# A four-stage transformer block: chunk plan in the first stage, rotary tables ahead of other loads, third-stage loads issued in the second

### Which function is being tuned?

```python
x = x + tanh(g_xattn[0]) * L0_xattn(layernorm(x), ctx, key_mask, Wq, Wk, Wv, Wo)      # 16 heads of 8
x = x + tanh(g_ffn[0])   * L0_ffn(layernorm(x), wqkv, q_scale, k_scale, wo, ...)      # 2 layers, 8 heads of 64, window 64
x = x + tanh(g_xattn[1]) * L1_xattn(layernorm(x), ctx, gamma, beta, Wq, Wkv, Wo, bo, full_mask)  # 16 heads of 64
x = x + tanh(g_ffn[1])   * L1_ffn(layernorm(x), Wg, bg, W1, W2, W3)                   # 8 experts, top 2

def rotary_xpos(q, k):                        # second stage; q, k are l2norm(...) * q_scale / k_scale
    q = q * cos * scale + rotate_half(q) * sin * scale
    k = k * cos / scale + rotate_half(k) * sin / scale

def L1_xattn(x, context, ...):                # third stage
    xn = (x - mu) * rsqrt(var + 1e-5) * ln_gamma + ln_beta
    q = xn @ Wq
    k, v = split(context @ Wkv)
    dots = where(mask, q k^T / 8, -inf)       # mask: 1024 x 6404
    return softmax(dots) v @ Wo + bo
```

### What does the change do?

1. `plan_chunks` is called in stage A: TensorE sums the counts with one extra matmul, in the first half of head groups 1, 2 and 3 after the fourth of the 17 turns, into row 0 of the idle half of `acc`, and waits until VectorE has copied the first of them. VectorE does the plan behind the second tail. Its one-hot table of 52x52 is made in six pieces of at most 9 rows, in a buffer of 512 columns. The loop of TensorE over turns is split in two for this.
2. In stage B the rotary tables, the scales and the gate arrive on a semaphore of their own (`tab_loaded`), and the other five loads on `first_loaded`, which VectorE awaits only after the tables are made.
3. The context, the query weights, gamma, beta, bias and the transposed key weights of stage C are loaded into buffers of their own, by issues that stand in stage B's queue behind that stage's weights (3.6 MB).

```diff
+PLAN = dict(total=(2, CHUNKS), turns=(1, CHUNKS // 2), whole=(1, CHUNKS // 2), odd=(0, 1),
+            last=(1, CHUNKS - 1), part=(0, CHUNKS // 2 - 1), masked=(2, CHUNKS))
+PLAN_ROWS = HALF // CHUNKS
+def plan_chunks(dve, order, met, rows, sizes, room, iota, todo, plan):
+    seen_at, whole_at, zeros, whole_sum, part_sum, place = (rows[:, n, :] for n in range(6))
+    order(dve.tensor_scalar(whole_at, met, float(P * TOK), None, ALU.is_equal))
+    order(dve.tensor_scalar(seen_at, met, 1.0, None, ALU.min))
+    order(dve.tensor_tensor(seen_at, seen_at, whole_at, ALU.subtract))
+    order(dve.memset(zeros, 0.0))
+    order(dve.tensor_tensor_scan(whole_sum, whole_at, zeros, 0.0, ALU.add, ALU.add))
+    order(dve.tensor_tensor_scan(part_sum, seen_at, zeros, 0.0, ALU.add, ALU.add))
+    order(dve.tensor_scalar(place, part_sum, whole_sum[:, CHUNKS - 1:CHUNKS], None, ALU.add))
+    order(dve.tensor_copy(sizes[:, 0:1], place[:, CHUNKS - 1:CHUNKS]))
+    order(dve.tensor_tensor(place, place, seen_at, ALU.mult))
+    order(dve.tensor_tensor(seen_at, whole_sum, whole_at, ALU.mult))
+    order(dve.tensor_tensor(place, place, seen_at, ALU.add))
+    for r in range(0, CHUNKS, PLAN_ROWS):
+        n = min(PLAN_ROWS, CHUNKS - r)
+        sq = [1, n, CHUNKS]
+        hot = room[:, 0:n * CHUNKS].rearrange("o (c k) -> o c k", k=CHUNKS)
+        order(dve.tensor_tensor(hot, place.unsqueeze(1).to_broadcast(sq), iota[:, 0, r:r + n].unsqueeze(2).to_broadcast(sq), ALU.is_equal))
+        order(dve.tensor_tensor(hot, hot, iota[:, 1:2, :].to_broadcast(sq), ALU.mult))
+        order(dve.reduce_sum(zeros[:, r:r + n], hot, AX))
+    order(dve.tensor_scalar(todo[:, 0:CHUNKS], zeros, float(CHUNKS - 1), None, ALU.add))
+    order(dve.tensor_scalar(sizes[:, 0:1], sizes[:, 0:1], 2.0, None, ALU.max))
+    for n, size in ((1, sizes[:, 0:1]), (2, whole_sum[:, CHUNKS - 1:CHUNKS])):
+        order(dve.tensor_scalar(zeros[:, 0:CHUNKS // 2], iota[:, 0, 1::2], size, None, ALU.is_le))
+        order(dve.reduce_sum(sizes[:, n:n + 1], zeros[:, 0:CHUNKS // 2], AX))
+    order(dve.tensor_scalar(sizes[:, 2:3], sizes[:, 2:3], 1.0, None, ALU.max))
+    order(dve.scalar_tensor_tensor(sizes[:, 3:4], sizes[:, 1:2], -2.0, sizes[:, 0:1], ALU.mult, ALU.add))
+    order(dve.tensor_copy(plan[:, 0:4], sizes[:, 0:4]))
+    order(dve.tensor_scalar(plan[:, 4:5], sizes[:, 0:1], -1.0, None, ALU.add))
+    order(dve.tensor_tensor(plan[:, 5:6], sizes[:, 1:2], sizes[:, 2:3], ALU.subtract))
+    order(dve.scalar_tensor_tensor(sizes[:, 4:5], sizes[:, 2:3], -2.0, sizes[:, 0:1], ALU.mult, ALU.add))
+    order(dve.tensor_scalar(plan[:, 6:7], sizes[:, 4:5], 2.0, None, ALU.add))
...
+        iota = sb("iota", [1, 2, CHUNKS])
+        plan_rows = sb("plan_rows", [1, 7, CHUNKS])
+        sizes = sb("sizes", [1, 8])
...
+            sp.dma_start(iota[:, :, :].rearrange("o a c -> o (a c)"), d["iota"].rearrange("(o n) -> o n", o=1)).then_inc(iota_loaded, 16)
...
                 count_seen()
             tail(1, 1)
+            planning = Order(dve, plan_own)
+            dve.wait_ge(iota_loaded, 16)
+            dve.wait_ge(count_done, 1)
+            planning(dve.tensor_copy(plan_rows[:, 6, :], acc[0:1, 1, 0:CHUNKS]))
+            dve.sem_inc(met_read, 1)
+            plan_chunks(dve, planning, plan_rows[:, 6, :], plan_rows, sizes, rden[0:1, :], iota, d["todo"], d["plan"])
...
                 for half in range(2):
                     u = g * 2 + half
                     turn(g, half, 0, (u, half), first=True)
-                    with pe.Fori(1, TURNS - 1) as i:
+                    if half == 0:
+                        with pe.Fori(1, 4) as i:
+                            turn(g, half, i, (u, half))
+                        with pe.If(g > 0):
+                            pe.wait_ge(tail_done, g * 2 + 2)
+                            pe.wait_ge(fmask_read, 4)
+                            pe.matmul(acc[0:1, 1, 0:CHUNKS], ones[:, 0:1], d["seen"][:, :], start=True, stop=True, skip_group_check=True).then_inc(count_done, 1)
+                            pe.wait_ge(met_read, 1)
+                    with pe.Fori(4 if half == 0 else 1, TURNS - 1) as i:
                         turn(g, half, i, (u, half))
                     turn(g, half, TURNS - 1, (u + 1, 1 - half))
...
-    sq = [1, CHUNKS, CHUNKS]
-    order(dve.tensor_tensor(hot, place.unsqueeze(1).to_broadcast(sq), iota[:, 0, :].unsqueeze(2).to_broadcast(sq), ALU.is_equal))
-    order(dve.tensor_tensor(hot, hot, iota[:, 1:2, :].to_broadcast(sq), ALU.mult))
-    order(dve.reduce_sum(zeros, hot, AX))
-    order(dve.tensor_scalar(todo[:, 0:CHUNKS], zeros, float(CHUNKS - 1), None, ALU.add))
...
-        NFIRST = 4 + 2 * LAYERS + 6
+        NTAB = 4 + 2 * LAYERS + 1
+        NFIRST = 5
...
-            sp.dma_start(iota[:, :, :].rearrange("o a c -> o (a c)"), d["iota"].rearrange("(o n) -> o n", o=1)).then_inc(iota_loaded, 16)
             n = 0
             for i in range(4):
-                n += load(rot[:, i], d["rot"][i].rearrange("(t p) f -> p t f", p=P), first_loaded)
+                n += load(rot[:, i], d["rot"][i].rearrange("(t p) f -> p t f", p=P), tab_loaded)
             for l in range(LAYERS):
-                n += load(qk_scale[:, 0, l], d["q_scale"][l].partition_broadcast(P), first_loaded)
-                n += load(qk_scale[:, 1, l], d["k_scale"][l].partition_broadcast(P), first_loaded)
+                n += load(qk_scale[:, 0, l], d["q_scale"][l].partition_broadcast(P), tab_loaded)
+                n += load(qk_scale[:, 1, l], d["k_scale"][l].partition_broadcast(P), tab_loaded)
+            n += load(gate[:, :], d["gate"].partition_broadcast(P), tab_loaded)
+            assert n == NTAB, n
+            n = 0
             n += load(keep[:, :], d["keep"].partition_broadcast(P), first_loaded)
-            n += load(gate[:, :], d["gate"].partition_broadcast(P), first_loaded)
             n += load(shift[:, :], d["shift"], first_loaded)
             n += load(carry[:, :], d["carry"], first_loaded)
...
             assert n == NLOAD, n
+            d["ahead"](sp)
             sp.wait_ge(zeroed, 1)
...
-            act.wait_ge(first_loaded, 16 * NFIRST)
+            act.wait_ge(tab_loaded, 16 * NTAB)
             act.activation(tgate[:, :], gate[:, :], ACT.Tanh).then_inc(gate_ready, 1)
...
-            dve.wait_ge(iota_loaded, 16)
-            dve.wait_ge(count_done, 1)
-            hot = tab[0:1].rearrange("o a b c f -> o (a b c f)")[:, 0:CHUNKS * CHUNKS].rearrange("o (c k) -> o c k", k=CHUNKS)
-            plan_chunks(dve, order, psX[0:1, 0:CHUNKS], rows, sizes, hot, iota, d["todo"], d["plan"])
-            dve.wait_ge(first_loaded, 16 * NFIRST)
+            dve.wait_ge(tab_loaded, 16 * NTAB)
             for l in range(LAYERS):
...
             order(dve.memset(xt[:, :], 0.0))
             dve.wait_ge(zeroed, 1)
+            dve.wait_ge(first_loaded, 16 * NFIRST)
...
-            pe.wait_ge(ones_ready, 1)
-            pe.matmul(psX[0:1, 0:CHUNKS], ones[:, 0:1], d["seen"][:, :], start=True, stop=True).then_inc(count_done, 1)
             pe.wait_ge(first_loaded, 16 * NFIRST)
             pe.wait_ge(zeroed, 1)
...
         @block.sync
         def _(sp):
-            sp.dma_start(ctxT[:, :], d["ctxT"]).then_inc(ctx_loaded, 16)
-            sp.dma_start(wq[:, :], d["wq"]).then_inc(wq_loaded, 16)
-            for i, n in enumerate(("gamma", "beta", "bo")):
-                sp.dma_start(gb[:, i, :], d[n].partition_broadcast(P)).then_inc(wq_loaded, 16)
-            sp.dma_start(wkT[:, :, :], d["wkT"].rearrange("(c p) n -> p c n", p=P)).then_inc(wq_loaded, 16)
             sp.dma_start(gate[:, :], d["gate"].partition_broadcast(P)).then_inc(loaded, 16)
             sp.dma_start(wk[:, :], d["wk"]).then_inc(loaded, 16)
             sp.dma_start(wv[:, :], d["wv"]).then_inc(loaded, 16)
...
             if stage == "B":
+                ctxT = ctx.enter_context(nc.sbuf_tensor("ctxT", [CDIM, PADDED], F32))
+                wq = ctx.enter_context(nc.sbuf_tensor("wq", [P, TOK], F32))
+                wkT = ctx.enter_context(nc.sbuf_tensor("wkT", [P, PAIRS, CDIM], F32))
+                gb = ctx.enter_context(nc.sbuf_tensor("gb", [P, 3, DIM], F32))
+                ctx_loaded = ctx.enter_context(nc.semaphore("ctx_loaded"))
+                wq_loaded = ctx.enter_context(nc.semaphore("wq_loaded"))
+                def ahead(sp):
+                    sp.dma_start(ctxT[:, :], t["ctxT"]).then_inc(ctx_loaded, 16)
+                    sp.dma_start(wq[:, :], t["c_wq"]).then_inc(wq_loaded, 16)
+                    for i, n in enumerate(("c_gamma", "c_beta", "c_bo")):
+                        sp.dma_start(gb[:, i, :], t[n].partition_broadcast(P)).then_inc(wq_loaded, 16)
+                    sp.dma_start(wkT[:, :, :], t["c_wkT"].rearrange("(c p) n -> p c n", p=P)).then_inc(wq_loaded, 16)
                 local_transformer(nc, "b_", x, ident, dict(
                     wqkv=t["b_wqkv"], wo=t["b_wo"], w1=t["b_w1"], w2=t["b_w2"], b1=t["b_b1"], b2=t["b_b2"], lg=t["b_lg"],
```

(21 more changed lines are left out.)

### Where does the old version spend its time?

How to read it: one execution, slowest core, us unless ns; L and a number is a source line. 1 busy time by engine, 2 the same in 40 slices (tenths; PEclk the granted TensorE clock), 3 DMA queues, 4 the chain that set the end, 5 groups by cost and what they waited for, 6 DMA issues and landing times. The chain is left out here.

```text
span 2060.5 us, 34471 instructions
## 1 busy us (share of the span) xinstructions
PE 1721.3 (84%) x9988; PEld 619.5 (30%) x10028; DVE 861.0 (42%) x1053; ACT 1265.5 (61%) x1526; POOL 509.8 (25%) x1062
## 2 busy tenths in 40 slices
PE   6899999999999999247656664599999999957997
PEld 3311111111111111025444443333333333343343
DVE  5305610100101010657767674366666666743323
ACT  4799999999999999135555453444444444401221
POOL 2333333333333333011111110333233344300000
PEclk9999999999999999567877786799999999978999
DMA  6661252000000000400000002600000000011110
GB/s 173 108 128 53 31 68 33 0 0 0 0 0 0 0 0 0 113 16 11 16 11 11 11 11 50 181 0 0 0 0 0 0 0 0 0 32 47 51 58 28
DMA packets 50865, 63.98 MB, mean 31 GB/s; under 512 B 11168, under 2 KB 41994, under 8 KB 49762
## 3 DMA queue, kind: packets, MB, share of 16 engines
q1 hardware_dynamic: 50818, 63.43, 13.3%
HBM read 50.98 MB, written 6.67 MB: 28 GB/s over the span
## 5 line engine op out<-in xcount | busy, mean ns | idle before, releaser
L400 ACT ACTIVATE a_probs<-a_psS 128x1536 f32<-128x1536 f32 x544 | 735.4, 1458 | 20.9 <-PE a_psS L639 19.7
L647 PE MATMUL a_acc<-a_probs,a_VS 128*32 128x512 f32 x3264 | 436.0, 606 | 0.0
L639 PE MATMUL a_psS<-a_QT,a_KT 64*128 64x512 bf16 x1638 | 327.6, 385 | 30.8 <-ACT a_probs L400 27.5
L1809 DVE TENSOR_TENSOR c_ring<-c_ring 128x1024 f32<-128x1024 f32 x160 | 235.4, 1502 | 114.1 <-ACT c_ring L1696 114.1
L516 DVE COPY a_accS<-a_acc 128x512 f32<-128x512 f32 x8 | 5.5, 692 | 642.3 <-PE a_acc L647 642.3
L1696 ACT ACTIVATE c_ring<-c_psS 128x1024 f32<-128x1024 f32 x176 | 179.8, 1021 | 91.5 <-PE c_psS L1914 54.0
L326 POOL COPY a_VS<-a_V 128x36 f32 x408 | 89.4, 219 | 438.0 <-PE a_acc L647 438.0
L639 PEld LDWEIGHTS a_psS<-a_QT,a_KT 64*128 64x128 bf16 x1638 | 60.4, 93 | 436.1 <-ACT a_probs L400 190.7
L1908 PE MATMUL c_psS<-c_QP,c_KT 64*128 64x512 f32 x712 | 189.9, 633 | 0.4 <-issue 0.4
L1953 PE MATMUL c_acc<-c_ring,c_VS 128*64 128x512 f32 x704 | 172.2, 606 | 2.2 <-ACT c_ring L1696 2.2
L322 POOL COPY a_KT<-a_K 128x256 bf16 x408 | 153.3, 403 | 60.8 <-PE a_psS L639 57.6
(11 more groups left out here) (336 smaller groups left out, 2084.0 us busy)
## 6 DMA issues: line engine op xcount, KB each, us to landing
a_K<-a_k_parts SPq DMA_DIRECT2D x36, 208.0 KB
a_K<-in_full_mask SPq DMA_DIRECT2D x4, 1664.0 KB, 13.6
c_mask<-in_full_mask SPq DMA_DIRECT2D x1, 6656.0 KB, 29.1
d_w<-in_d_w SPq DMA_DIRECT2D x24, 256.0 KB, 3.5
a_k_parts<-a_K SPq DMA_DIRECT2D x11, 384.0 KB, 2.7
b_vs<-b_v SPq DMA_DIRECT2D x32, 128.0 KB, 2.3
d_wb<-d_wscratch SPq DMA_DIRECT2D x8, 512.0 KB, 5.2
a_K<-a_tail SPq DMA_DIRECT2D x6, 416.0 KB
```

The lines of the kernel that those rows point to most:

```text
L400: act.activation(probs[:, k, :], psS[k % 2][:, :], ACT.Exp).then_inc(exps, 1)
L639: last = pe.matmul(psS[k % 2][:, r * HALF:(r + 1) * HALF], KT[rows, c, j // 2, :], QT[rows, half, j // 2, :], start=True, stop=True)
L647: last = pe.matmul(acc[SLOT * j:SLOT * (j + 1), half, :], VS[:, c, SLOT * j:SLOT * (j + 1)], probs[:, b // 3, b % 3 * HALF:(b % 3 + 1) * H ...
L1809: dve.tensor_tensor(dsum[:, :, cols], dsum[:, :, cols], probs[:, s, :, cols], ALU.add).then_inc(summed, 1)
```

### How fast was the old version?

| | |
|---|---|
| time, median of 3 runs | 2061.25 us (2061.22 to 2061.62) |
| the profiled execution's own time | 2062.32 us |
| its span in the profile | 2060.5 us |
| mean granted TensorE clock | 0.918 |
| busy: PE, ACT, DVE, POOL | 1721.3, 1265.5, 861.0, 509.8 us |
| stage A ends, stage B starts | about 840 and 845 us from the span's start |
| stage B ends, stage C starts | about 1276 us |
| stage D starts | about 1838 us |

### What happened to the run time?

The edit saved 1.1% of the run time.

The changed kernel took 2038.15 us (median of 4 executions, 2035.57 to 2040.28) against 2061.27 us before (2061.22 to 2061.62). The ratio is 0.9887, 95% interval 0.987 to 0.9904: about 23 us less. Four more executions of the same kernel on another occasion gave 2039.91 us against 2061.03 us, ratio 0.9897, interval 0.988 to 0.9913: about 21 us less. Over all 8 executions of after and 30 of before the medians are 2039.8 and 2061.3 us, 21.5 us apart.

What follows compares the result with a forecast made beforehand. The prediction took the path to run through two stage starts where TensorE stands idle, VectorE holding the second's and awaiting loads at the third's. 2061.25 - 10.8 - 10.7 + 1 = 2040.8 us; predicted 2041 us, range 2038 to 2046.5 us.

Steps and rivals of the forecast that it cites:

- the plan's 14.2 us give 10.8 us, the rest becomes a wait for the band: Second stage's start: without the plan, tables end near 861 us; first tile waits for the band until about 862.5 us.
- 10.7 us at the third stage's start: Third stage's start: VectorE's 10.69 us wait for the last query-side load goes; all behind it moves up 10.7 us.
- 1 us in the first stage: First stage: three extra matmuls, the wait for VectorE's copy and the split loop interrupt TensorE, costing 1 us in all.
- feared loss of 9 us at each visit: First stage: each TensorE interruption costs 9 us through lost lead and lower clock, 27 us in all; slower, chance 0.02.
- the early loads delay nothing: Second stage: the 3.6 MB of early loads run beside the first two tiles and delay nothing needed soon.
- the sum of 2040.8 us: Whole kernel: 2061.25 us before, less 10.8 and 10.7 us at two stage starts, plus 1 us in the first stage.

### Why the prediction came close and its range was too tight

The prediction was 2041 us with a range of 2038 to 2046.5 us; the kernel took 2038.15 us, and by the ratio to the kernel before 0.9887 x 2061.25 = 2037.96 us: on the lower end of the range and just under it.

**The main cause of the gain** is the end of two idle times of TensorE at stage starts. At the start of the second stage, two things bounded the first tile: VectorE's plan of 14.2 us with the rotary tables of 6.8 us behind it, and the last of the first loads. With both the plan moved and the tables made ahead of that load, the first tile came 11.5 us sooner and the kernel took 2050.76 instead of 2061.03 us. With the plan moved alone it took 2057.35 us, since VectorE then waited 8.86 us for that load before it could begin the tables; with the tables ahead alone it took 2061.86 us against 2061.75 us. At the start of the third stage, the loads issued a stage ahead removed a wait of 10.7 us of VectorE; alone they brought 2050.55 us against the same 2061.03 us. The two gains, 10.3 and 10.5 us, add to 20.8 us, and the whole change brought 21.1 us against the same executions of the kernel before.

**The step "the plan's 14.2 us give 10.8 us, the rest becomes a wait for the band"** was right in its mechanism and mis-sized. The trace after shows a wait of 1.27 us for the band, but the first tile came at 861.7, not 862.5 us: the band landed about 1 us sooner, its issue having moved up from 854.03 to 852.99 us. Before and after:

```profile
854.03 0.47 SPq L891 DMA_DIRECT2D b_band<-in_band  x1
```

```profile
852.99 0.47 SPq L911 DMA_DIRECT2D b_band<-in_band  x1
```

The stage started 0.2 us sooner, and the small load of `iota` no longer stood ahead. Counted from the stage's start, the gain is 11.5 instead of 10.8 us.

**The step "10.7 us at the third stage's start"** was right for the wait. It left out 0.5 us: VectorE's add of beta took 1.73 us before, because GpSimd's cast of the key weights was released by the same load and ran beside it, and takes 1.22 us now. With the loads put back to the third stage the add took 1.73 us again. The cast was 1.87 us long beside it and 0.82 us by itself. The Trainium skill's "SBUF — State Buffer", section "Who interferes with whom", says that VectorE and GpSimd share a port pair under an exclusive lock, and that a VectorE instruction with two SBUF inputs contends for it with a GpSimd instruction that reads SBUF; by the page the one that issues second is blocked for the other's whole instruction. The trace agrees to within 0.14 us: the cast was issued at 1294.47 us, 0.04 us behind VectorE's multiply by gamma that lasted until 1295.66 us, and ended at 1296.34 us, 0.68 us behind the multiply, where it takes 0.82 us by itself; the add, issued at 1295.69 us, then ended at 1297.42 us, 1.08 us behind the cast, where it takes 1.22 us by itself.

**The step "1 us in the first stage"** was close, with 1.5 us measured: the first visit of TensorE to the count left ScalarE without scores for 0.97 us, the other two visits cost under 0.1 us each, and the main loop grew by 1.2 us in all (656.06 to 657.25 us between the first and the last tail). The way to the second stage grew by another 0.3 us (15.86 to 16.15 us), which the prediction did not have. The feared loss of 9 us at each visit did not come; the granted clock stayed at 1.00 there.

**The step "the early loads delay nothing"** was right: the first three tiles took 53.4 us with them, and 53.8 us in a kernel without them, at the same granted clock of 0.69.

The terms that the traces show sum to -11.5 - 10.7 - 0.5 + 1.2 + 0.3 = -21.2 us, or 2040.1 us, and 8 executions of the changed kernel have a median of 2039.8 us.

**The steps that failed** are two sizes, not the mechanism. First, the gain at the second stage's start was put at 10.8 us and measured 11.5 us, and that at the third stage's start was put at 10.7 us and measured 11.2 us; with 1.5 instead of 1 us lost in the first stage, the sum of 2040.8 us stood 0.7 us too high. Second, and larger, the sum took 2061.25 us as a fixed point and put the difference between executions of one kernel at nothing; the three executions known then agreed within 0.4 us. Thirty executions of the kernel before lay between 2059.6 and 2063.9 us, and eight of the changed kernel between 2035.6 and 2041.0 us. The 2038.15 us of the first four stand 1.9 us under the 2040.1 us of the terms, and the 2039.91 us of four more executions of the same kernel do not: on which side of the range's end the time fell was chance.

Two traces of the unaltered changed kernel show where this difference comes from: 1.7 us at the start of the first stage and 2.2 us in the first three tiles of the second, where the same 162 matmuls were busy 24.8 us at a granted clock of 0.69 or 27.1 us at 0.65. Two traces of the kernel before show the same step there, 53.9 or 55.7 us. The first trace after the change had the lucky side of both, and the first trace of before the unlucky one, which makes 4.0 of the 4.9 us by which the distance of the two traces, 26.4 us, exceeds that of the medians, 21.5 us.

**Left open**: the first head pair of the third stage took 65.7 to 66.1 us in three traces of kernels without the plan's move or the early loads, and 64.3 to 64.4 us in all five with one of them or both. In the three the granted clock was still at 0.50 in a stretch of 5 us in which it was 0.72 in the kernel with the plan moved alone. The end of that stage, from DVE's last copy of `c_acc` on, took 32.2 to 32.7 against 31.9 us. The kernel with the plan moved alone and the one with the early loads alone both show the 1.5 us, and a second trace of the kernel before did not, which speaks against plain chance; neither part has an instruction of its own in that stretch, but the buffers of the third stage's context and weights are allocated in the second stage in all five. Whether it is chance, or comes with that layout, was not tried. By the medians the plan moved alone saved 3.7 us, where its own rows give 5.3 - 1.2 - 0.3 = 3.8 us, so no lasting gain of 1.5 us shows.

The last tiles of the second stage took 115.4 to 116.0 us in the three traces of kernels with a changed second stage but without the early loads, and 111.6 to 111.8 us in the other five. The kernel with the tables ahead alone speaks for chance: its traced execution took 2064.11 us, 2.2 us more than its median, and the median is that of the kernel before. For the other two this isn't settled.

### What carries over to other kernels?

Where a stage start has a chain of small work and a group of loads behind one semaphore, price each against the other: the first tile comes at the later of the two, so taking out 14.2 us of work brought the first tile 5.3 us forward, splitting the semaphore 0, and both together 11.5 us. Buffers and the issues of the next stage's first loads can stand in the stage before when the DMA queue is idle there; the wait that goes was worth its full length here, 10.7 us of VectorE, where the work behind it is a serial chain. A range for the time of this kernel, whose TensorE goes idle and returns many times, has to hold some 2 us on either side for the moments at which its clock rises: thirty executions spread over 4.3 us, though the first three agreed within 0.4 us.

### What did the runs show of the hardware beyond the expected?

- The stretch of the last tiles of the second stage took 111.6 to 111.8 us or 115.4 to 116.0 us, with nothing between, for the same 573 matmuls, at a granted clock of 0.78 or 0.75. That is the largest step seen, 3.6 to 4.4 us; the ten tiles ahead took about 1 us less in the same traces (233 against 234 us). It came in three of eight traces, one of them of a kernel whose instructions there are the ones of before.
- A wait of 0.94 us of TensorE in the middle of a dense stretch, in which the granted clock was 1.00, left it at 1.00.
- GpSimd's cast and VectorE's multiply and add of two SBUF operands were released by one load. The cast, begun 0.04 us behind the multiply, took 1.05 us longer than by itself, the add behind it 0.5 us longer, and the multiply no longer.
- Behind the 3.6 MB of early loads the issue of one small copy from SBUF to SBUF held SyncE for 8.99 and 10.08 us in two traces, against 0.55 us without the loads in that stage. No consumer came later for it: the first three tiles took 53.4 us in the first of these traces and 53.8 us without the loads.
